# Second attention: normalising from 32 equal rows of sums beside the result, in place of turning the sums to the queries and back

### What is the reference?

```python
x = x + _L0_conv_ref(_gn(x), ...)      # first attention (patches), not touched
x = x + _L1_conv_ref(_gn(x), Wq, bq, Wk, bk, Wv, bv)

# _L1_conv_ref: x is (2, 32, 48, 48), n = 48 * 48 = 2304
q, k, v = (_conv1x1(x, W, b).reshape(b, c, n) for ...)
scores = jnp.einsum('bci,bcj->bij', q, k)
attn = jax.nn.softmax(scores, axis=-1)
out = jnp.einsum('bcj,bij->bci', v, attn)
```

### What does the change do?

The value groups and the sums take other row groups of the bank: the sums of exponentials, 32 equal rows, go to the row group in which the image's result stands, the values to the three others. One matmul with `fold` (three stacked unit matrices, and zeros at the sums' group) adds the value groups. VectorE takes the reciprocal of the 32 rows of sums, multiplies the added groups by it, and adds `x1`.

```diff
-            def sums_to_queries(n):
+            def fold_groups(n):
+                b = n // NCH
                 pe.wait_ge(S["o_copied"], n + 1)
                 if n:
                     pe.wait_ge(S["o_done"], n)
                 projected(first_slot(n + 1) if n < 4 else second_slot(min(n, 8)))
-                for t in range(IT):
-                    last = mm(ps[:, 2, CH + (C + 1) * t:CH + (C + 1) * (t + 1)], fin[:, P * t:P * t + P], wt("selo"),
-                              start=True, stop=True)
-                last.then_inc(S["ot_mm"], 1)
-
-            def sums_back(n):
-                b = n // NCH
-                pe.wait_ge(S["ot_norm"], n + 1)
-                for t in range(IT):
-                    last = mm(ps[C * b:C * b + C, 2, P * t:P * t + P], onorm[:, t], wt("ident"), start=True, stop=True)
-                last.then_inc(S["o_back"], 1)
+                mm(ps[C * b:C * b + C, 2, 0:CH], wt("fold")[:, C * b:C * b + C], fin[:], start=True, stop=True)\
+                    .then_inc(S["o_back"], 1)
...
+                b = n // NCH
                 for h in range(2):
-                    for f in range(GROUP):
-                        mm(ps[32 * f:32 * f + 32, 7, 0:CH], vst[n // NCH][:, GROUP * (s + h) + f],
+                    for f, g in enumerate(value_groups(b)):
+                        mm(ps[32 * g:32 * g + 32, 7, 0:CH], vst[n // NCH][:, GROUP * (s + h) + f],
                            ex[:, (GROUP * (k + h) + f) % EX], start=(s + h == 0), stop=(s + h == STEPS - 1))
-                    last = mm(ps[96:128, 7, 0:CH], wt("ones")[:, 0:C], es[:, (k + h) % ES], start=(s + h == 0),
+                    last = mm(ps[C * b:C * b + C, 7, 0:CH], wt("ones")[:, 0:C], es[:, (k + h) % ES], start=(s + h == 0),
                               stop=(s + h == STEPS - 1))
...
-                    if s == TOQ_AT and n >= 1:
-                        sums_to_queries(n - 1)
-                    if s == BACK_AT and n >= 1:
-                        sums_back(n - 1)
+                    if s == FOLD_AT and n >= 1:
+                        fold_groups(n - 1)
...
                 if n:
-                    act.wait_ge(S["ot_mm"], n)
+                    act.wait_ge(S["o_back"], n)
+                    act.wait_ge(S["o_den"], n)
                 nc.scalar.copy(fin[:], ps[:, 7, 0:CH]).then_inc(S["o_copied"], 1)
...
-            def means(n):
-                dve.wait_ge(S["ot_mm"], n + 1)
-                if n:
-                    dve.wait_ge(S["o_back"], n)
-                o = ps[:, 2, CH:CH + (C + 1) * IT].rearrange("p (t c) -> p t c", c=C + 1)
-                own(V.reciprocal(rz2, o[:, :, C]))
-                own.wait()
-                V.tensor_tensor(onorm[:], o[:, :, 0:C], rz2.rearrange("p (t o) -> p t o", o=1).to_broadcast([P, IT, C]),
-                                ALU.mult).then_inc(S["ot_norm"], 1)
+            def denominators(n):
+                b = n // NCH
+                dve.wait_ge(S["o_copied"], n + 1)
+                V.reciprocal(rden[C * b:C * b + C], fin[C * b:C * b + C]).then_inc(S["o_den"], 1)
...
             def finish(n):
...
-                V.tensor_tensor(res[r, n % 2], ps[r, 2, 0:CH], x1[r, CH * c:CH * c + CH], ALU.add).then_inc(S["o_done"], 1)
+                dve.wait_ge(S["o_den"], n + 1)
+                own(V.tensor_tensor(rden[r], ps[r, 2, 0:CH], rden[r], ALU.mult))
+                own.wait()
+                V.tensor_tensor(res[r, n % 2], rden[r], x1[r, CH * c:CH * c + CH], ALU.add).then_inc(S["o_done"], 1)
...
-                    if p == TOQ_AT and n >= 1:
-                        means(n - 1)
+                    if p == FOLD_AT and n >= 1:
+                        denominators(n - 1)
                     if p == BACK_AT and n >= 1:
                         finish(n - 1)
...
+def value_groups(b):
+    return [g for g in range(GROUP + 1) if g != b]
```

More of the change, by code:

```diff
@@ L75 @@
 PARTS_AT = 4
-COPY_AT, TOQ_AT, BACK_AT = 9, 3, 4
+COPY_AT, FOLD_AT, BACK_AT = 9, 3, 4
 K0, Q0, K1, Q1 = ([(b, w, c) for c in range(NCH)] for b in range(B) for w in range(2))
@@ L90 @@
 _at = 0
-for _name, _n in [("ident", P), ("wall", P), ("sel", C), ("selo", C + 1), ("ones", SR), ("b1", 1),
+for _name, _n in [("ident", P), ("wall", P), ("sel", C), ("fold", 2 * C), ("ones", SR), ("b1", 1),
                   ("b2", 1), ("ba", 1), ("bd", 1), ("bq", 1), ("bk", 1), ("bv", 1), ("a1", 1), ("a2", 1), ("aa", 1),
@@ L213, in build @@
         fin = put("fin", [P, CH], F32, o); o += 4 * CH
-        onorm = put("onorm", [P, IT, C], F32, o); o += 4 * IT * C
+        rden = put("rden", [B * C, CH], F32, o_r)
         res = put("res", [B * C, 2, CH], F32, o); o += 8 * CH
@@ L246, in build @@
         mhl = small[:, 160:172].rearrange("p (k j t) -> p k j t", k=2, t=IT)
-        rz2 = small[:, 186:189]
         bd6 = small[0:B * C, 184:185]
@@ L259, in build @@
             "v_mm", "v_copied", "a_mm", "a_max", "m_parts", "m_row", "s_mm", "s_exp", "ex_sum", "ex_sum_dve", "o_mm", "o_copied",
-            "ot_mm", "ot_norm", "o_back", "o_done", "out_done0", "out_done1", "dve", "pool"]}
+            "o_den", "o_back", "o_done", "out_done0", "out_done1", "dve", "pool"]}
         block = ctx.enter_context(nc.Block())
@@ L1473, in pack @@
     put("sel", slice(0, P), np.tile(np.eye(C, dtype=np.float32), (4, 1)))
[L1474 to L1478, removed]
+    c0 = COLS["fold"][0]
+    for b in range(B):
+        for g in value_groups(b):
+            w[C * g:C * g + C, c0 + C * b:c0 + C * b + C] = np.eye(C, dtype=np.float32)
     put("ones", slice(0, P), 1.0)
```

### What did one profiled run look like?

One profiled execution on the slowest core, in us unless ns is written; L12 is line 12 of the kernel. 1 busy time (PEld: TensorE's weight loads), 2 busy tenths in 40 slices (PEclk: granted clock), 3 DMA queues, 4 the chain that ended last, 5 costly groups with the idle time before them and its releaser, 6 DMA issues.

```text
span 405.7 us, 7142 instructions
## 1 busy us (share of the span) xinstructions
PE 366.8 (90%) x2414; PEld 279.2 (69%) x2414; DVE 300.2 (74%) x542; ACT 262.7 (65%) x603; POOL 250.5 (62%) x245
## 2 busy tenths in 40 slices
PE   3799997789899999879879999999999999999895
PEld 3687976789897888867447956666566666666542
DVE  4659358988888888879888677677678677768622
ACT  2564657689887788957265466766765665555561
POOL 4153374766667466662320388778778878888951
PEclk9699999999999999989999599999999999999999
DMA  5002510361010000000000000000000000000000
GB/s 145 0 2 31 87 51 0 86 83 43 11 35 19 25 27 25 29 0 2 2 0 0 0 3 2 7 7 0 6 6 7 0 8 6 2 6 7 7 1 10
DMA packets 6899, 7.97 MB, mean 20 GB/s; under 512 B 4240, under 2 KB 4880, under 8 KB 6704
## 3 DMA queue, kind: packets, MB, share of 16 engines
q1 hardware_dynamic: 6720, 7.39, 9.0%
q10 hardware_dynamic: 144, 0.14, 0.1%
HBM read 1.47 MB, written 0.59 MB: 5 GB/s over the span
## 4 chain that ended last, share of the span: by engine, by line
PE 60%; DVE 15%; ACT 9%; POOL 7%; issue 5%; DMA 2%; SPq 0%; DVEq 0%; ACTq 0%; POOLq 0%
PE ps L737 13%; PE ps L787 12%; PE ps L770 8%; PE ps L624 5%; PE ps L653 4%; PE ps L606 4%; POOL rsum L446 4%; POOL prob L421 3%; ACT yt L981 3%; DVE yb L1211 2%; PE ps L747 2%; DVE small L1250 2%; PE ps L756 2%; PE ps L589 2%; PE ps L705 2%
## 5 line engine op out<-in xcount | busy, mean ns | idle before, releaser
L1316 DVE TENSOR_REDUCE small<-ps 128x1 f32<-128x512 f32 (+1 forms) x180 | 107.3, 633 | 39.2 <-PE ps L737 36.7
L1052 ACT ACTIVATE ex<-ps 128x384 f32<-128x384 f32 x216 | 91.1, 492 | 58.2 <-PE ps L770 58.2
L466 POOL TENSOR_TENSOR es<-ex 128x384 f32<-128x384 f32 x69 | 69.5, 1007 | 42.7 <-PE ps L789 23.5
L469 POOL TENSOR_TENSOR es<-es,ex 128x384 f32<-128x384 f32 x69 | 69.5, 1007 | 5.4
L446 POOL TENSOR_TENSOR rsum<-rsum,prob 128x576 f32<-128x576 f32 x36 | 50.7, 1407 | 35.6 <-DVE rsum L1240 35.6
L737 PE MATMUL ps<-kst,qst 96*128 96x512 f32 (+1 forms) x180 | 70.0, 449 | 2.0 <-DVE qst L1309 1.2
L737 PEld LDWEIGHTS ps<-kst,qst 96*128 96x128 f32 x180 | 43.7, 256 | 25.2 <-DVE small L1316 21.2
L770 PE MATMUL ps<-qst,kst 98*128 98x384 f32 x216 | 54.9, 358 | 1.8 <-DMA qst<-small 1.6
L787 PE MATMUL ps<-ex,vst 128*32 128x384 f32 x432 | 53.7, 492 | 0.8 <-issue 0.8
L789 PE MATMUL ps<-es,wts 128*32 128x384 f32 x144 | 53.2, 492 | 0.0
L606 PE MATMUL ps<-yb,gt 120*128 120x120 f32 (+2 forms) x360 | 48.7, 283 | 3.7 <-ACT gt L907 1.4
(11 more groups left out here) (145 smaller groups left out, 585.2 us busy)
## 6 DMA issues: line engine op xcount, KB each, us to landing
prob<-prob SPq DMA_DIRECT2D x12, 252.0 KB, 2.8
mrest<-mst SPq DMA_DIRECT2D x6, 144.0 KB, 5.7
mst<-mst SPq DMA_DIRECT2D x4, 192.0 KB, 4.6
x<-in_x SPq DMA_DIRECT2D x2, 288.0 KB, 4.2
out<-res SPq DMA_DIRECT2D x12, 48.0 KB, 1.5
wts<-in_w SPq DMA_DIRECT2D x1, 512.0 KB, 5.4
wh<-wl SPq DMA_DIRECT2D x4, 108.0 KB, 3.3
qst<-small SPq DMA_DIRECT2D x24, 1.5 KB, 2.0
```

Source lines behind the costliest of these rows:

```text
L466: own(nc.gpsimd.tensor_tensor(v, ex[:, k % EX], ex[:, (k + 1) % EX], ALU.add))
L469: nc.gpsimd.tensor_tensor(v, v, ex[:, (k + 2) % EX], ALU.add).then_inc(S["ex_sum"], 1)
L1052: A(ex[:, k % EX], ps[:, 4 + k % 3, 0:CH], ACT.Exp).then_inc(S["s_exp"], 1)
L1316: V.reduce_max(mx[:, n % 2, t, u:u + 1], ps[:, unit_bank(k), 0:MAXU[u][1]], AX.X).then_inc(S["a_max"], 1)
```

### How long did it take before?

| | |
|---|---|
| time, median of 3 runs | 406.78 us (406.43 to 408.18) |
| the profiled execution: its time, its span | 407.47 us, 405.7 us |
| busy, share of the span: TensorE | 366.8 us, 90% |
| VectorE | 300.2 us, 74% |
| ScalarE | 262.7 us, 65% |
| GpSimd | 250.5 us, 62% |
| in 240 to 270 us: TensorE, VectorE busy of 30 us | 29.58 us, 21.48 us |

### Faster or slower?

Slower: a run takes 10.7% more time than it did.

The changed kernel takes 450.74 us (median of 4 runs, 450.05 to 451.41) beside 407.38 us of the kernel before: a ratio of 1.1065, with a 95% interval of 1.1032 to 1.1099. It is 43.4 us slower.

A forecast was written before the change was run, and what follows sets the result against it. TensorE sets the pace in the second attention, gated by VectorE's stretch. Ten chunks at 3.2 to 3.8 us longer (32 to 38 us) plus about 1 us of tail, TensorE's saving hidden, gave 440 us, range 430 to 449.

The forecast's parts named there:

- VectorE's stretch decides: Second attention, per chunk: VectorE's divide, next maxima and finishing already gate TensorE, so added VectorE work there lengthens the chunk.
- TensorE's saving: Second attention: one 384-column matmul replaces two turns of the sums, freeing 0.75 us of TensorE per chunk, 9 us over twelve.
- The reciprocal's length: VectorE's division: reciprocal of 384 columns instead of three, at roughly 10 ns per further element, takes 3.4 to 4.0 us.
- The stretch: VectorE between turns: loses 0.43 us, gains the wide reciprocal and a 0.6 us finishing pass, 0.36 us formerly idle: 3.2 to 3.8 us longer.
- The clock: TensorE in the second attention: its clock is at full speed there; no cost of a slower clock was counted.
- The other side: Reciprocal at one element per nanosecond, about 0.5 us: stretch grows 0.2 us per chunk, about 406 us; faster 0.06, same 0.06.
- The end: Tail of the kernel: a 3.4 us reciprocal against a turn, a division and a turn back adds about 1 us.
- a late transfer for the last chunk: Maxima whose transfer the next chunk awaits: counted among the ten chunks that lengthen, 32 to 38 us together.

### Why the prediction missed its range, and what in it held

**The main cause.** The wide reciprocal takes 2.54 us of VectorE, where the short one and the product took 0.43 us, and it lies between the maxima of step 3 and those of step 5, which TensorE waits for. With an ordinary product of 0.73 us in its place the changed kernel took 411.68 us instead of 450.74, and with that reciprocal added alone to the kernel before, the time went from 407.38 to 443.9 us (ratio 1.0896). The 43.4 us fall into three parts, by differences of medians: 450.74 - 434.14 = 16.6 us are the half clock behind TensorE's waits, gone when TensorE is given matmuls on constants in them; 434.14 - 411.68 = 22.5 us are the reciprocal in place of a plain pass at full clock, of which the profiles put some 18 us into nine longer chunks (16.96 for 14.94 us) and 4.3 us behind the tenth division; 411.68 - 407.38 = 4.3 us are the rest of the change, with the plain pass in it. In the chunk read, 1.79 of the 2.03 us between the two stretches are the pass itself; the rest is the last addition of finishing, which came earlier in an addition of GpSimd and took 1.14 for 0.65 us, less what other steps gave back.

**That VectorE's stretch decides, and TensorE's saving is hidden: right.** The forecast took 0.75 us of TensorE per chunk as freed and expected no time from it, as VectorE's stretch would hide it. With the plain pass TensorE was busy 0.3 us less in a chunk, and the chunk was 0.4 us longer.

**The reciprocal's length, 3.4 to 4.0 us: mis-sized.** It took 2.54 us. The forecast drew a slope of 10 ns per element from two short reciprocals, 154 and 174 ns, of which only the second read PSUM; so part of those 20 ns was not the element count; that PSUM made it is likely, not shown. With the wide one the slope is (2536 - 154) / 383 = 6.2 ns. The reading that it is several ns, not one, held. The Trainium skill, "VectorE: DVE Perf Modes", section "First, the fixed hardware budget", tells of an iterated division with a repeat count of 8; at one cycle each of the 0.96 GHz that the page's section "Specifications" gives, an estimate would be 384 x 8.3 ns = 3.2 us. The trace has 2.54 us, and the measurement decides.

**The stretch, 3.2 to 3.8 us longer per chunk: mis-sized, above all for that reason.** From the division's start to TensorE's fourth unit of step 5 it grew by 2.38 us. By VectorE's timelines, the part up to the next chunk's maxima grew by 2.08 us (2.46 for 0.38); the maxima's own steps gave 0.34 us back and the idle wait ahead of finishing 0.4 us; finishing took 1.63 us for 0.50 us, 1.13 us more, where one pass of 0.6 us had been counted. The bounds of these parts in the kernel before, beside the rows that stand ahead of the forecast:

```profile
280.68 0.16 DVE L1324 TENSOR_REDUCE small<-small 128x3 f32<-128x15 f32 x1
...
283.39 2.38 DVE L1316 TENSOR_REDUCE small<-ps 128x1 f32<-128x512 f32 x4
```

**The clock: the step that failed.** The forecast wrote that TensorE's clock is at full speed, which was so before, carried it over to a kernel in which TensorE waits, and so put the cost of a slower clock at nothing. There the mean granted clock of a chunk is 0.82 to 0.91, for 1.00 before: of its two levels, 2.4 and 1.2 GHz, the lower holds behind the waits, and a round of the value sums takes 0.86 us there for 0.50 us. This cost 1.89 us per chunk beyond the stretch, 16.6 us in all by the run in which the waits were filled. The Trainium skill, "TensorE: Matmul & The Clock Gate", section "HAM oscillation — how this bites in real kernels", tells of a like pattern in a kernel that waits for transfers, some 3 to 5 us at a time: each wait lets the clock down, and the next tile starts slow. The rows agree in the pattern, with a return to 0.49 us later in the chunk, but here waits of only 0.74 and 1.66 us were enough, and the measurement decides.

**The sum: 440 us forecast, 430 to 449; 450.74 measured.** The forecast's own terms, ten times 3.2 to 3.8 us and 1 us on 406.78 us, give 440 to 446 us, so it stood at their lower end. A stretch taken too long (about 1.1 us per chunk too much, by the reciprocal) and a clock left out (1.9 us per chunk too little) partly cancelled: that the time came out only 1.7 us above the range is luck. Direction and place were right; the reciprocal's size was not, and the clock was not in the sum. By the two profiles, whose spans differ by 42.4 us, nine chunks took 38.4 us more, the end 5.3 us more, and what lies ahead of the first division 1.3 us less.

**The other side, "about 406 us" with a reciprocal at ordinary rate: close, but too low for the pass that was tried.** With a product in the reciprocal's place the kernel took 411.68 us; its stretch was 4.23 us for 3.88 us, 0.35 us longer, where 0.2 us had been counted. The product reads two inputs in SBUF and took 0.73 us, not 0.5; it took 0.55 us in the last chunk, with GpSimd idle, so a pass with one input may come nearer to the forecast. That was not tried.

**The end, about 1 us more, and a late transfer for the last chunk, counted as a tenth chunk of 3.2 to 3.8 us: right in kind, a little short.** From the tenth division on the kernel took 5.3 us more; 2.85 us of that is the longer wait for the maxima's transfer (4.06 for 1.21 us).

### What carries over to other kernels?

Price a changed instruction by its element count and its operation: 32 x 384 cost VectorE 2.54 us as a reciprocal and 0.73 us as a product, so a division on few columns should not be widened without looking at who waits behind it. Saved TensorE work paid nothing here, as another engine ended the stretch. When a change makes a saturated TensorE wait, ask whether the clock will fall behind the waits and what that costs: here 1.9 us per chunk beside 2.4 us of longer stretch.

### What was not expected of the hardware?

Waits of 0.74 and 1.66 us, with one matmul between them, put TensorE at half clock behind them, in the chunk shown and, by the granted clock of 0.82 to 0.91, in each of the nine; so did 0.97 and 0.49 us in the chunk read with the reciprocal alone; a single wait of 0.68 us, with the plain pass, left it at full speed. Filling the waits with work that nobody reads paid 16.6 us.

The last addition of finishing, two inputs in SBUF over 32x384, took 0.98 us on average and 1.14 us in the chunk shown, but 0.55 us at the very end, where GpSimd had nothing left to add. GpSimd's addition under way at its start, in the timeline of the changed kernel:

```profile
292.56 0.99 POOL L465 TENSOR_TENSOR es<-ex 128x384 f32<-128x384 f32 x1
```

and with the product in the reciprocal's place:

```profile
283.13 1.00 POOL L465 TENSOR_TENSOR es<-ex 128x384 f32<-128x384 f32 x1 [0.55 <-PE ps L780]
```

VectorE's addition ended 0.41 us behind the end of GpSimd's in both: begun at 292.82 it ended at 293.96, behind 293.55, and begun at 283.89 it ended at 284.54, behind 284.13. So it took 1.14 us in the one and 0.65 us in the other. In the changed kernel this distance was 0.41 or 0.42 us in eleven of twelve chunks; in the twelfth GpSimd was idle. In these rows the length of the pass, above 0.55 us, goes by how much of GpSimd's addition is still to come, so an instruction made longer ahead of it changed its length too. The Trainium skill, "GPSIMD Engine Reference", section "1. Specifications", says that GpSimd shares SBUF interfaces with VectorE and contends with its instructions of two SBUF inputs; the rows agree, though no run here took GpSimd's additions away.
